# The last chunk's second half takes the full-rate output product and moves ahead of the first half

### What is the reference?

```python
x = _layernorm(x + attention(x))          # x: 8 x 256 tokens x 128
def _tlin(x, w, s): return jnp.einsum('bsi,oi->bso', x, w) * s
h = silu(_tlin(x, w1_w, w1_s)) * _tlin(x, w2_w, w2_s)      # 128 -> 512
h = gelu(_tlin(h, h1_w, h1_s), approximate=False)          # 512 -> 512
h = gelu(_tlin(h, h2_w, h2_s), approximate=False)          # 512 -> 512
x = _layernorm(x + _tlin(h, w3_w, w3_s))                   # 512 -> 128
```

### Which lines change?

The second half of the last chunk (unit 4, columns 256 to 511) leaves `downt`. Its four activated blocks are rounded (`hi 2 3 k`, 256 columns, out of `last` instead of `ring`), the low parts are subtracted (`lo 2 3 k`), and it takes `down 4`, `z 4`, `ztr 4`. Its `hidh` products come two at a time and ahead of the first half; `down 4` stands behind `hidh 0 1`, ahead of the first half's third block, and `ztr 4` between `hidh 0 2` and `hidh 0 3`. VectorE makes all four low parts between chunk 2's statistics and its normalisation. The first half keeps `downt 0`.

```diff
@@ tables
-TOLD = {3: (0, 3), 4: (1, 3), 5: (0, 7)}
+TOLD = {3: (0, 3), 5: (0, 7)}
...
-        (0, 2): 0, (0, 3): 2, (1, 2): 1, (1, 3): 0, (2, 2): 2}
+        (0, 2): 0, (0, 3): 2, (1, 2): 1, (1, 3): 0, (2, 2): 2, (2, 3): 1}
...
-          (1, 3): (0, 2), (2, 2): (0, 3)}
+          (1, 3): (0, 2), (2, 2): (0, 3), (2, 3): (1, 2)}
@@ PE_ORDER
-    @2; hid 2 2 3 @5; hidh 0 0 @1; hidh 1 0 @7; down 2 @3; downt 1 0 @04; hidh 1 1 @6; ztr 2 @2; hidh 1 2 @5;
-    downt 1 1; hidh 1 3 @1; downt 1 2; hidh 0 1 @7; downt 1 3; hidh 0 2 @3; hidh 0 3 @6; downt 0 0 @25;
-    downt 0 1-7
+    @2; hid 2 2 3 @5; hidh 1 0 @7; hidh 1 1 @1; down 2 @3; hidh 1 2 @6; ztr 2 @2; hidh 1 3 @5;
+    hidh 0 0 @1; hidh 0 1 @7; down 4 @4; hidh 0 2 @0; ztr 4 @3; hidh 0 3 @6; downt 0 0 @25; downt 0
+    1-7
@@ DVE_ORDER
-    zbn 2; nrm1 2; zres 4; zbn 4; nrm1 4; zres 3; zbn 3; zres 5; zbn 5; zrec 3;
+    zbn 2; lo 2 3 0-3; nrm1 2; zres 4; zbn 4; nrm1 4; zres 3; zbn 3; zres 5; zbn 5; zrec 3;
@@ ACT_ORDER
-    3; hi 2 2 3; acth 0 0; acth 1 0; z 2; acth 1 1-3; acth 0 1-3; zroot 3;
+    3; hi 2 2 3; acth 1 0; z 2; hi 2 3 0; acth 1 1; hi 2 3 1; acth 1 2; hi 2 3 2; acth 1 3; hi 2 3 3;
+    acth 0 0-1; z 4; acth 0 2-3; zroot 3;
@@ where the half is read and written
+        def cut_of(b):
+
+            return slice(HW, CW) if b[:2] == (2, LAST) else slice(0, CW)
+
         def ring_of(b):
-            return ring[:, place[b] % RING, :]
+            return last[:, b[2], HW:] if b[:2] == (2, LAST) else ring[:, place[b] % RING, :]
@@ hi
+                    elif b[:2] == (2, LAST):
+                        act.wait_ge(last_ready, nth["acth", 1, ob])
...
-                    nc.scalar.activation(hidden[slot][:, 0, ob, :], ring_of(b), ACT.Copy).then_inc(hi_ready, 1)
+                    nc.scalar.activation(hidden[slot][:, 0, ob, cut_of(b)], ring_of(b), ACT.Copy).then_inc(hi_ready, 1)
@@ lo
-                    v.tensor_tensor(t[:, 1, b[2], :], ring_of(b), t[:, 0, b[2], :].bitcast(F32), ALU.subtract)\
+                    cut = cut_of(b)
+                    v.tensor_tensor(t[:, 1, b[2], cut], ring_of(b), t[:, 0, b[2], cut].bitcast(F32), ALU.subtract)\
```

More of the change, by code:

```diff
@@ L332, in zres_no @@
             order = [s[1] for s in dve_steps if s[0] == "zres"]
-            return sum(UNITS[v][2] - UNITS[v][1] if UNITS[v][0] == LAST else 1 for v in order[:order.index(u) + 1])
+            return sum(UNITS[v][2] - UNITS[v][1] if v in TOLD else 1 for v in order[:order.index(u) + 1])
         def zbn_tiles(u):
@@ L693, in _ @@
                                     s3_row[:].unsqueeze(1).broadcast_to([P, KB, P]), ALU.mult).then_inc(w3s_ready, 1)
-                elif s[0] == "zres" and UNITS[s[1]][0] == LAST:
+                elif s[0] == "zres" and s[1] in TOLD:
                     u = s[1]
@@ L780, in into @@
                     elif old[0] == "downt":
-                        pe.wait_ge(zres_ready, zres_no((5, 4)[i[0]]))
+                        pe.wait_ge(zres_ready, zres_no(5))
                 return psum[:, bank[s][which], :]
```

### What does the profiler show before the change?

One profiled execution on the slowest core, in us unless ns is written; L12 is line 12 of the kernel. 1 busy time (PEld: TensorE's weight loads), 2 busy tenths in 40 slices (PEclk: granted clock), 3 DMA queues, 4 the chain that ended last, 5 costly groups with the idle time before them and its releaser, 6 DMA issues.

```text
span 171.5 us, 2546 instructions
## 1 busy us (share of the span) xinstructions
PE 164.6 (96%) x792; PEld 131.9 (77%) x792; DVE 124.8 (73%) x259; ACT 101.2 (59%) x166; POOL 78.9 (46%) x88
## 2 busy tenths in 40 slices
PE   7899998999999999999999999999999999999990
PEld 2677575657988875888888888888888888889990
DVE  0349999999999997992535989674469984431573
ACT  2260699011115319655469994777999988674361
POOL 2007699999998994990200542204007640000220
PEclk9999999999999999999999999999999999999999
DMA  4999994011000000000000000010000100000022
GB/s 122 303 297 423 301 287 135 0 24 41 0 0 4 0 0 0 2 0 4 0 0 2 0 4 0 0 61 0 4 0 2 59 4 0 0 0 4 0 69 65
DMA packets 8271, 9.51 MB, mean 55 GB/s; under 512 B 896, under 2 KB 6208, under 8 KB 8256
## 3 DMA queue, kind: packets, MB, share of 16 engines
q1 hardware_dynamic: 7968, 9.06, 16.7%
q10 hardware_dynamic: 288, 0.25, 0.5%
HBM read 8.23 MB, written 1.07 MB: 54 GB/s over the span
## 4 chain that ended last, share of the span: by engine, by line
PE 73%; DVE 8%; POOL 6%; DMA 4%; issue 3%; ACT 3%; ACTq 1%; POOLq 0%; DVEq 0%
PE psum L879 42%; PE psum L839 13%; PE psum L838 6%; POOL xs_b L428 4%; DMA kd<-in_kd 4%; PE psum L824 3%; DVE prod_a L626 2%; PE psum L811 2%; PE psum L855 2%; DVE tok L734 1%; PE psum L804 1%; POOL rstd L408 1%; DVE stats L716 1%; DVE xs_a L626 1%; PE psum L924 1%
## 5 line engine op out<-in xcount | busy, mean ns | idle before, releaser
L879 PE MATMUL psum<-hidden,wr 128*128 128x512 f32 (+1 forms) x312 | 67.6, 372 | 0.0
L879 PEld LDWEIGHTS psum<-hidden,wr 128*128 128x128 f32 x312 | 54.2, 188 | 9.7 <-POOL hidden L446 0.2
L685 DVE TENSOR_TENSOR hidden<-ring,hidden 128x512 fp32r<-128x512 f32 x36 | 27.0, 763 | 23.3 <-ACT hidden L565 23.3
L545 ACT ACTIVATE ring<-psum,scales 128x512 f32<-128x512 f32 x44 | 29.8, 687 | 18.8 <-PE psum L879 18.4
L565 ACT ACTIVATE hidden<-ring 128x512 fp32r<-128x512 f32 x44 | 26.7, 629 | 2.7 <-DVE ring L679 2.2
L440 POOL TENSOR_TENSOR kv<-tok,k 128x512 f32<-128x512 f32 x16 | 16.7, 1069 | 19.1 <-PE psum L839 16.8
L645 DVE TENSOR_REDUCE y<-qy 128x64 f32<-128x512 f32 x32 | 20.7, 670 | 0.1
L636 DVE TENSOR_TENSOR qy<-psum,tok 128x512 f32<-128x512 f32 x32 | 20.7, 673 | 0.0
L446 POOL TENSOR_TENSOR hidden<-ring,hidden 128x512 fp32r<-128x512 f32 x8 | 11.8, 1483 | 18.7 <-ACT hidden L565 18.7
L839 PE MATMUL psum<-kv,toep 128*128 128x256 f32 x64 | 19.0, 379 | 0.0
L406 POOL TENSOR_SCALAR rstd<-mv 128x4 f32<-128x4 f32 (+1 forms) x8 | 2.2, 278 | 33.8 <-DVE mv L719 27.4
(11 more groups left out here) (96 smaller groups left out, 238.5 us busy)
## 6 DMA issues: line engine op xcount, KB each, us to landing
w<-in_w SPq DMA_DIRECT2D x4, 704.0 KB, 8.8
toep<-lags_out SPq DMA_DIRECT2D x8, 256.0 KB, 5.6
tok<-in_x SPq DMA_DIRECT2D x4, 256.0 KB, 3.3
wx<-in_xT SPq DMA_DIRECT2D x3, 256.0 KB, 6.1
out_x<-tok SPq DMA_DIRECT2D x3, 256.0 KB, 2.0
spec<-in_spec SPq DMA_DIRECT2D x1, 385.0 KB, 5.9
wx<-in_first SPq DMA_DIRECT2D x1, 320.0 KB, 4.3
bqkv<-in_bqkv ACTq DMA_DIRECT2D x1, 192.0 KB, 4.4
```

The source lines that it names most:

```text
L545: nc.scalar.activation(ring_of(b), src, func, scale=scale).then_inc(act_ready, 1)
L685: v.tensor_tensor(t[:, 1, b[2], :], ring_of(b), t[:, 0, b[2], :].bitcast(F32), ALU.subtract)\
L879: ins = nc.tensor.matmul(out, wt, xt, start=(i == 0), stop=(i == len(todo) - 1))
```

### What were the times without the change?

| what | value |
|---|---|
| time, median of 3 | 172.96 us (172.77 to 173.4) |
| the profiled execution | 173.3 us |
| its span in the profile | 171.5 us |
| TensorE (PE) matmul busy | 164.6 us, 96% of the span |
| VectorE (DVE) busy | 124.8 us, 73% |
| ScalarE (ACT) busy | 101.2 us, 59% |
| GpSimd (POOL) busy | 78.9 us, 46% |
| ScalarE, one rounding of 128x512 (L565) | 0.63 us |
| granted clock of TensorE | 9 tenths or more in all 40 slices |

### What happened to the run time?

The edit cost 0.75% of the run time.

The kernel takes 174.36 us after the change (173.81 to 174.67, 6 runs) against 172.92 us before (172.57 to 173.4, 6 runs): ratio 1.0075, 95% interval 1.0044 to 1.0105. The predicted time was 173.2 us, with a range that ended at 174.1.

What follows compares the result with a forecast made beforehand. The prediction took the start of the second half's residual on VectorE to bound the kernel, with TensorE's end in slack. It added 0.25 us to 172.96, giving 173.2 us, range 172.5 to 174.1 us.

Steps and rivals of the forecast that it cites:

- The clock: Rival in the follow-up runs, no chance given: the clock, fallen to half at 168.2 us, slows the kernel's end.
- The step that failed: From VectorE's end to the kernel's end: 0.25 us added to the old time 172.96, giving 173.2 us.
- TensorE's own end, near 166.75, has slack: End of TensorE's products: near 166.75 us, not on the path, so most of its saving gains nothing.
- What bounds the arithmetic: Chain after chunk 2's transposes, on VectorE: the end is set by when the second half's residual can start.
- TensorE's work: 16 plain products (2.11 us) out, eight 256-column products (half of 2.16) and two transposes (half of 0.60) in: about 0.7 less.
- The stall of about 0.1 us: TensorE's output product, reached at 161.4 us, is held about 0.1 us at the fourth block, ending near 162.6.
- Four low parts: VectorE's four low parts of the second half: an estimated 0.38 us each, the fourth there near 162.2 us.
- ScalarE's last rounding: ScalarE: four roundings of about 0.41 us and three activations of 0.47; the last rounding ends near 161.3 us.
- The residual's start: VectorE, second half: starts about 0.28 us later than at 163.60 us, after transposes that end near 163.85.
- What that gives at VectorE's end: The later residual moves the end of VectorE's line, and so the kernel, by 0.25 us.
- The way named for a slower time: Low parts wait behind the statistics, TensorE stalls 0.8 us at the fourth block: 174.1 us; slower by over 0.5%: chance 0.20.

### Why was the prediction wrong?

**The main cause.** The measured loss of 1.44 us (172.92 to 174.36) is TensorE's instruction fetch meeting the last output transfer. The taken branch of TensorE's program ends in a jump over the other branch; behind it two 16 KB packets of instructions are fetched by DMA (q8 in the profile). In the changed kernel's trace TensorE reaches this jump 0.9 us earlier (164.94 against 165.83 us), and the second packet starts at 169.9 us, during the last output, where it started at 171.2, behind it. Measured from the end of the last normalisation, the packet comes 1.25 us behind it instead of 2.23. A sixteenth of the output's packets lands only at 172.1 us, and the kernel ends when it has landed. With the second branch, and so the jump, left out of both kernels, they take 172.45 us (before) and 172.49 us (changed): the loss is gone. Leaving out the jump takes the changed kernel from 174.36 to 172.49 us, 1.87 us, and its ratio to the kernel before from 1.0075 (1.0044 to 1.0105) to 0.9966 (0.9944 to 0.9988). The kernel before gains 0.57 us by it (173.02 to 172.45), but the interval of its ratio, 0.9958 to 1.0011, includes 1, so this gain is not sure. The reverse was shown too: the kernel before with 1 us of TensorE's products left out is slower (173.48 us against 172.82 for the whole kernel beside it, ratio 1.0054), and with TensorE waiting ahead of its jump as well it takes 173.02 us (ratio 1.0013). One run didn't decide: with 1.06 us of idle products added behind the changed kernel's last one, the times spread from 172.75 to 174.83 us.

The clock is not the cause. It fell to half at 168.24 us in the changed kernel's trace, but the last normalisation took 0.34 us under it against 0.35 under the full clock, and the changed kernel's longest run (174.67 us) had its highest mean clock, 0.996.

**The step that failed** is the one from VectorE's end to the kernel's end. The prediction added the shift at VectorE's end to the old time, 172.96 + 0.25 = 173.2 us, and held that "TensorE's own end, near 166.75, has slack". That carried the tail, from the end of the last normalisation to the end of the span, over as a constant. It was 2.57 us before and 3.84 us after; no term of the sum was there for it, and the upper end of the range, 174.1, was built around a stall of TensorE alone.

**What bounds the arithmetic: right.** The prediction held that the end is set by when VectorE can start the second half's residual (its sum with the old tokens), and not by TensorE's own end. The chain after the change left TensorE at the transposes of the second half, and ran on VectorE and GpSimd from there. What bounds the kernel behind that was missed, as said.

**TensorE's work: right in sign.** Times here and below are counted from the start of chunk 2's last low part on VectorE, which the change doesn't touch; it came at 154.95 us before and at 154.60 after, so the profiled execution of after was 0.35 us ahead. Forecast was about 0.7 us less in products; the last product ended 0.54 us earlier. The forecast end, 166.75 us less the 0.35 us, is 166.4; measured 166.27. The stall of about 0.1 us forecast at the fourth low part did not come: 40 products of 256 columns ran in 5.03 us, 0.126 us each, without a gap. Four low parts took 1.40 us together, 0.35 each where 0.38 was estimated. ScalarE's last rounding, forecast near 161.3 us, ended at 160.40 (160.75 with the 0.35 us added); this changed nothing, as VectorE didn't wait for it.

**The residual's start: right in direction, somewhat late in size.** Forecast was 0.28 us later than at 163.60 us, so 163.88. Measured was 163.41 us, which is 163.76 with the 0.35 us added: 0.16 us later, and 0.12 earlier than forecast, about the stall that did not come. By the timeline, where the old residual starts at 163.52 us and overlaps the normalisation ahead of it, the shift is 0.24 us (8.81 against 8.57).

**What that gives at VectorE's end: mis-sized.** Forecast 0.25 us later, measured 0.09 (14.09 against 14.00), so this term was 0.16 us too large. From the residual to its normalisation the one 256-column operation helped (2.30 us against 2.36), and the last tile's residual no longer waited for TensorE (2.98 us from that normalisation to the end against 3.07). The two kernels with the jump left out, 0.04 us apart in time, agree.

**The way named for a slower time** was a stall of TensorE of 0.8 us by late low parts, 174.1 us. The time came out beyond it by another way; no such stall is in the trace.

**What the wait did not mend.** With TensorE held ahead of its jump until VectorE's last residual, the changed kernel took 173.38 us, 0.56 us above the kernel before. The first packet after the jump, at 168.23 us, is then between two outputs; SyncE's issue of the last tile takes 0.78 us instead of 0.33, and the tail is 2.46 us against 2.01 with the jump left out. That it is this packet that keeps the rest was not shown by itself; that the rest is not the new order is shown by the two kernels without the jump.

The Trainium skill, "Runtime: NRT & Kernel Launch", section "Instruction fetch mechanics", calls the cost of crossing a 16 KiB boundary mostly hidden. The trace agrees in the middle of the kernel, where q8 packets come every 21 to 35 us: one starts at 100.72 us before the change, and TensorE is busy for all 20 us from 100 to 120. At the end, where the packets stand behind a taken jump, the fetch isn't hidden: 1.27 us more of tail. The Trainium skill's page "DMA: Bandwidth & Descriptors", section "Queues, rings and completion order", says that each DMA engine takes its queues in turn, a whole packet at a time. The trace fits this: the 16 KB packet took 0.95 us, and 18 of 288 output packets came behind it, the first at 170.87 us, as it ended (170.88).

### What carries over to other kernels?

Include the transfers behind the last arithmetic in the sum, and ask what else moves there when an engine ends earlier: here it was the engine's own instruction fetch after a jump. An engine that is off the critical path can cost time by finishing sooner. When a program holds a branch for a rare case, look at where its taken path jumps to, and at what is on the DMA engines in the 5 us behind the jump (here the two packets started 0.9 to 5.5 us behind it); compare the whole with a form that has no jump before judging a reordering near the end.

### What did the runs show of the hardware?

- One packet of 16 KB on the instruction queue, 0.95 us long, put the last landing off by about 1.6 us (172.14 us against 170.53 in the changed kernel without the jump, whose last normalisation ended 0.22 us later). The other 15 landings of the tile were there by 170.28 us. Where two such packets overlapped (165.96 to 167.66 and 166.80 to 168.85 us, the kernel before), 2 of 16 landings were late.
- Behind a jump two such packets follow, the first 0.92 to 0.98 us after the jump's record starts, in all six traces with a jump. By start they were 3.1 us apart (168.23 and 171.30; 165.37 and 168.44), 3.3 (168.38 and 171.70), 4.1 (165.88 and 169.94), 4.4 (166.80 and 171.18) and 4.6 us (166.54 and 171.10, the changed kernel with products added). In the last two another q8 packet was still under way when the first one started. The second packet starts 0.7 to 0.8 us after the jump's record ends (in the changed kernel 1.3).
- An output issue by SyncE took 0.33 us when its DMA engines were free, and 0.90 and 1.73 us when an earlier output was trickling behind an instruction packet in the same stretch (the kernel before; the same with eight products left out).
- The granted clock of TensorE fell to its lower level (0.5) at 168.24 us with TensorE idle since 166.27, but only at 171.25 us with it idle since 166.30 (the changed kernel with a wait ahead of the jump). No effect on the time was found.
